# Gated linear attention in a decoder kernel: from one pass over 128 tokens to two chunks of 64 with a carried state

### What is the reference?

```python
def step(S, inp):
    qt, kt, vt, gt = inp
    S = S * jnp.exp(gt)[..., None] + kt[..., None] * vt[..., None, :]
    yt = jnp.einsum('bhk,bhkv->bhv', qt, S)
    return (S, yt)
...
q = (x @ Wq.T).reshape(b, l, H, K) * K ** (-0.5)
k = (x @ Wk.T).reshape(b, l, H, K)
v = (x @ Wv.T).reshape(b, l, H, V)
g = jax.nn.log_sigmoid(x @ Wg.T).reshape(b, l, H, K)
y, final_state = _gla_recurrence(q, k, v, g)
o = _layernorm(y, gamma, beta) @ Wo.T
```

### What was edited?

- **Two chunks.** The 128 tokens of a sequence are cut into two chunks of 64. Scores are made within a chunk only: `kt` is 128 x 512 instead of 128 x 1024, each score matmul has 64 columns of weights instead of 128 and still moves 128 columns, and the two chunks' outputs lie on the two halves of the partitions of one bank.
- **Carried state.** What the first chunk gives to the second goes through a state: the keys of the first chunk, decayed to its end, are transposed (`turn_k`) and multiplied with the values (`states`), the product is masked to its heads, and one matmul per unit (`carried`) multiplies it with the decayed queries.
- **Values as weights.** The product with the values is turned around: the values of one head, padded to 32 columns, are the weights on 64 rows, and `att` moves through in 64 columns; four groups of 32 columns are addressed in turn, with even and odd heads summed in the same place. That makes 16 such matmuls a unit. The result is features by tokens and is copied by ScalarE (`heads`) and transposed back (`turn_y`).
- **Order.** The front work of the next group is cut into eight pieces, one after each unit's scores, and the closing work is done in pairs of sequences, some units later. The loop over groups is unrolled. The score banks, `k_feat`, `q_feat`, the values and the states have two buffers each. The norms are applied by ScalarE instead of VectorE, and the merge of the statistics has fewer steps that wait for one another.

```diff
@@ TensorE
+            def turn_k(x):
+                pe.wait_ge(k_used, x * KD + KD)
+                for h in range(2):
+                    pe.wait_ge(q_used, x * KD + (h + 1))
+                    for j in (2 * h, 2 * h + 1):
+                        for k in range(KD):
+                            col = P * (KD * (j % 2) + k)
+                            last = nc.tensor.transpose(bank_f[h][0:CH, col:col + P], k_end[:, k, j, :], g.ident[:])
+                    last.then_inc(keT_ps, 1)
...
+            def states(x):
...
+                    for j in (2 * h, 2 * h + 1):
+                        for k in range(KD):
+                            col = P * (KD * (j % 2) + k)
+                            values = v_pad[x % 2][0:CH, j, GH * k:GH * k + GH, :].rearrange(
+                                "p (n two) (e c) -> p n (two e) c", two=2, e=2)[:, :, 0:4:3, :]
+                            last = nc.tensor.matmul(bank_f[h][:, col:col + P].rearrange("p (n e c) -> p n e c", e=2, c=HK),
+                                                    ke_tok[:, j, k, :], values, start=True, stop=True)
+                    last.then_inc(state_ps, 1)
+
+            front = {0: turn_x, 1: lambda x: project(x, "g", g_ps, None, KD), 3: project_v,
+                     4: lambda x: project(x, "k", k_ps, v_ready, 2), 5: lambda x: project(x, "q", q_ps, k_used, KD),
+                     6: turn_k, 7: states}
+
+            def scores(u):
+                pe.wait_ge(qbd_ready, u + 1)
+                pe.wait_ge(kt_ready, u + 1)
+                if u >= 2:
+                    pe.wait_ge(att_ready, u - 1)
+                for b in range(CB):
+                    for c in range(2):
+                        last = nc.tensor.matmul(bank_s[u % 2][CH * c:CH * c + CH, b], kt[:, u % 2, b, CH * c:CH * c + CH],
+                                                qbd[:, u % 2, CB * c + b], start=True, stop=True)
+                last.then_inc(s_ps, 1)
+
+            def chunk(u, c):
+                x, j, k = u // UNITS, u % UNITS // KD, u % KD
+                tok = slice(CH * c, CH * c + CH)
+                for h in (*range(0, GH, 2), *range(1, GH, 2)):
+                    rows = slice(2 * HK * (h // 2), 2 * HK * (h // 2 + 1))
+                    last = nc.tensor.matmul(bank_h[u % 2][rows, tok], v_pad[x % 2][tok, j, GH * k + h, :],
+                                            att[tok, u % 2, h].rearrange("p n t -> p (n t)"),
+                                            start=(c == 0 and h % 2 == 0), stop=(h % 2 == 1))
+                return last
+
+            def carried(u):
+                x, j, k = u // UNITS, u % UNITS // KD, u % KD
+                pe.wait_ge(state_ready, x * 2 + j // 2 + 1)
+                pe.wait_ge(q_used, x * KD + (k + 1))
+                if u >= 2:
+                    pe.wait_ge(heads_ready, u - 1)
+                nc.tensor.matmul(bank_h[u % 2][:, CH:P], state[x % 2][:, KD * j + k, :], q_end[x % 2][:, k, j, :],
+                                 start=True, stop=False).then_inc(carried_ps, 1)
+
+            def second_chunk(u):
+                pe.wait_ge(att_ready, u + 1)
+                pe.wait_ge(v_ready, u // UNITS * 2 + u % UNITS // PAIR + 1)
+                pe.wait_ge(carried_ps, u + 1)
+                chunk(u, 1).then_inc(second_ps, 1)
+
+            def first_chunk(u):
+                pe.wait_ge(second_ps, u + 1)
+                chunk(u, 0).then_inc(heads_ps, 1)
+
+            def turn_y(u):
+                n = u // PAIR
+                pe.wait_ge(heads_ready, u + 1)
+                if u % PAIR == 0 and n >= 2:
+                    pe.wait_ge(added, n - 1)
+                nc.tensor.transpose(bank_y[n % 2][:, u % PAIR // KD, P * (u % KD):P * (u % KD) + P], y_head[:, u % 2, :],
+                                    g.ident[:]).then_inc(y_ps, 1)
+
...
+            def out(n):
+                pe.wait_ge(yT_ready, n + 1)
+                for j in range(2):
+                    for k in range(KD):
+                        last = nc.tensor.matmul(bank_y[n % 2][:, j, :], y_feat[:, k, P * j:P * j + P], w["o"][:, k, :],
...
-            def a(i, u):
-                pe.wait_ge(qbd_ready, i * UNITS + (u + 1))
-                pe.wait_ge(kt_ready, i * UNITS + (u + 1))
-                if u == 0:
-                    pe.wait_ge(v_ready, i * 2 + 2)
-                for h in range(2):
-                    if u >= 2:
-                        pe.wait_ge(att_ready, i * (2 * UNITS) + (2 * (u - 2) + h + 1))
-                    for b in range(NBLK // 2):
-                        blk = NBLK // 2 * h + b
-                        last = nc.tensor.matmul(scores(u, h)[:, b], kt[:, u % 2, blk, :], qbd[:, u % 2, blk],
-                                                start=True, stop=True)
-                    last.then_inc(s_ps, 1)
-
-            def b(i, u):
-                j, k = u // KD, u % KD
-                pe.wait_ge(att_ready, i * (2 * UNITS) + (2 * u + 2))
-                for h in range(GH):
-                    col = P * k + HK * h
-                    last = nc.tensor.matmul(bank_y[j // 2][:, j % 2, col:col + HK],
-                                            att[:, u % 2, h].rearrange("p n t -> p (n t)"),
-                                            v_tok[:, j, col:col + HK], start=True, stop=True)
-                last.then_inc(y_ps, 1)
...
+            def step(u, ahead, s):
+                if u < LAST:
+                    scores(u)
+                n = pair_at(u, PAIR + 4)
+                if n is not None:
+                    out(n)
+                if ahead is not None and s in front:
+                    front[s](ahead)
+                if u < LAST:
+                    carried(u)
+                if 1 <= u < LAST + 1:
+                    second_chunk(u - 1)
+                if 2 <= u < LAST + 2:
+                    turn_y(u - 2)
+                if 1 <= u < LAST + 1:
+                    first_chunk(u - 1)
+                n = pair_at(u, PAIR + 3)
+                if n is not None:
+                    turn_tok(n)
+            steps(step)
@@ ScalarE
+            def ends(x):
+                act.wait_ge(run_ready, 2 * x + 2)
                 for k in range(KD):
+                    for j in range(GROUP):
+                        tok, n = P * j, GROUP * k + j
+                        s_.activation(cross[:, k, j, 0:CH], run[:, k, tok:tok + CH], ACT.Exp, scale=-1.0,
+                                      bias=run[:, k, tok + CH - 1:tok + CH])
+                        last = s_.activation(cross[:, k, j, CH:], run[:, k, tok + CH:tok + P], ACT.Exp,
+                                             bias=neg_end[:, n:n + 1])
+                    last.then_inc(cross_ready, 1)
+
+            def heads(u):
+                act.wait_ge(heads_ps, u + 1)
+                if u >= 2:
+                    act.wait_ge(y_ps, u - 1)
+                s_.copy(y_head[:, u % 2, :], bank_h[u % 2][:, 0:P]).then_inc(heads_ready, 1)
+
...
+            def step(u, ahead, s):
+                n = pair_at(u, PAIR + 4)
+                if n is not None:
+                    y_keep(n)
+                if ahead is not None:
+                    if s == 0:
+                        feats(ahead)
+                    if s == 1:
+                        magnitudes(ahead)
+                    if s == 2:
+                        exps(ahead)
+                        logs(ahead)
+                    if s == 3:
+                        keep_v(ahead)
+                    if s == 5:
+                        ends(ahead)
+                if 1 <= u < LAST + 1:
+                    heads(u - 1)
+                if ahead is not None:
+                    if s == 4:
+                        spread(ahead)
+                    if s == 6:
+                        keep_ke(ahead)
+                n = pair_at(u, PAIR + 3)
+                if n is not None:
+                    y_apply(n)
+                if s == 3 and ahead is not None and ahead + 1 < GROUPS:
+                    norm_apply(ahead + 1)
+            steps(step)
@@ VectorE
+            def take(x, e, ps_ready, sign, whole, end, half, used):
                 for k in range(KD):
+                    dve.wait_ge(ps_ready, x * KD + (k + 1))
+                    dve.wait_ge(decays, x * 3 + sign)
+                    dve.wait_ge(cross_ready, x * KD + (k + 1))
+                    v.scalar_tensor_tensor(out=whole[:, k, :], in0=e[:, k, :], scalar=LIMIT, in1=bank_f[k][:],
+                                           op0=ALU.min, op1=ALU.mult)
+                    v.tensor_tensor(end[:, k], bank_f[k][:].rearrange("p (j t) -> p j t", t=P)[:, :, half],
+                                    cross[:, k, :, half], ALU.mult).then_inc(used, 1)
+
+            def keys(x):
+                if x:
+                    dve.wait_ge(keT_ps, x * 2)
+                take(x, ek, k_ps, 1, k_feat[x % 2], k_end, slice(0, CH), k_used)
...
+            def scale_k(u):
+                x, j, k = u // UNITS, u % UNITS // KD, u % KD
```

(172 more changed lines are left out.)

408 lines of the change are left out of this document (187 added, 221 removed).

### What does the profiler show before the change?

The page is one execution under the profiler, slowest core; times in us unless marked ns, Lnnn a source line. Parts: engine busy times, 40 slices in busy tenths (PEclk is TensorE's granted clock), DMA queues, the critical chain, the costliest instruction groups (busy, mean ns, idle before and its releaser), DMA issues. The chain is left out here.

```text
span 1338.3 us, 16375 instructions
## 1 busy us (share of the span) xinstructions
PE 1112.0 (83%) x5548; PEld 832.2 (62%) x5549; DVE 713.6 (53%) x1516; ACT 296.3 (22%) x601; POOL 293.3 (22%) x332
## 2 busy tenths in 40 slices
PE   4697978773999999994178999579898987799998
PEld 2354545452999999993045655377868675455665
DVE  5785868545222222222887634495866748644322
ACT  2323232210222222220033312203030303211010
POOL 3122232221111111112544200550523320000000
PEclk9887989775999999997579989778898978899999
DMA  6000000005545545453111000300000002100000
GB/s 209 0 1 16 0 16 0 16 27 222 189 165 191 180 173 196 168 185 122 47 48 41 6 1 0 136 1 1 0 0 0 0 0 95 32 1 16 16 16 16
DMA packets 30586, 85.32 MB, mean 64 GB/s; under 512 B 5329, under 2 KB 18642, under 8 KB 23762
## 3 DMA queue, kind: packets, MB, share of 16 engines
q1 hardware_dynamic: 27090, 75.37, 15.9%
q0 software_dynamic: 3456, 9.44, 2.1%
HBM read 75.49 MB, written 9.31 MB: 63 GB/s over the span
## 5 line engine op out<-in xcount | busy, mean ns | idle before, releaser
L979 PEld LDWEIGHTS e_bank_u<-e_x_feat,e_w 128*128 128x128 f32 x1248 | 148.3, 195 | 4.3 <-issue 1.3
L979 PE MATMUL e_bank_u<-e_x_feat,e_w 128*128 128x128 f32 x1248 | 148.8, 279 | 1.8 <-ACT e_x_feat L1003 1.8
L990 PE MATMUL e_bank_o<-moe_w,e_h_feat 128*128 x624 | 141.3, 380 | 0.6 <-DVE e_y_tok L1082 0.6
L990 PEld LDWEIGHTS e_bank_o<-moe_w,e_h_feat 128*128 128x128 f32 x624 | 115.8, 191 | 14.9 <-issue 1.0
L1074 DVE SCALAR_TENSOR_TENSOR e_h_feat<-e_tanh,e_bank_u 128x512 f32<-128x512 f32 x78 | 53.6, 687 | 129.6 <-ACT e_tanh L1011 129.6
L1011 ACT ACTIVATE e_tanh<-e_bank_u 128x512 f32<-128x512 f32 x78 | 46.6, 597 | 214.6 <-PE e_bank_u L979 214.6
L941 POOL DMA_INDIRECT e_x_tok<-xm_rows,e_slot_token x40 | 37.9, 947 | 243.2 <-PE e_bank_x L968 235.5
L1580 POOL TENSOR_TENSOR g_qbd<-g_q_feat,g_head 128x1024 f32<-128x1024 f32 x32 | 72.9, 2283 | 57.5 <-DVE g_q_feat L1770 37.3
L304 PE MATMUL bank_a<-h_feat,win 128*128 128x512 f32 x144 | 74.8, 666 | 10.9 <-DVE gate L612 8.6
L1638 PEld LDWEIGHTS g_bank_y<-g_v_tok,g_att 128*128 128x128 f32 x512 | 66.5, 209 | 2.9 <-issue 2.9
L1082 DVE COPY e_y_tok<-e_bank_o 128x256 f32<-128x256 f32 x39 | 16.5, 424 | 95.5 <-PE e_bank_o L990 95.5
(11 more groups left out here) (367 smaller groups left out, 1881.2 us busy)
## 6 DMA issues: line engine op xcount, KB each, us to landing
e_w<-in_moe_w SPq DMA_DIRECT2D x39, 1024.0 KB, 4.9
moe_w<-in_moe_w SPq DMA_DIRECT2D x8, 1024.0 KB, 8.9
slot_out<-e_y_tok SPq DMA_DIRECT2D x39, 128.0 KB, 1.9
moe_w<-in_ffn_w SPq DMA_DIRECT2D x3, 1024.0 KB, 9.3
xm_rows<-xm_tok SPq DMA_DIRECT2D x4, 512.0 KB, 2.9
k_v_feat<-in_ctx_feat SPq DMA_DIRECT2D x4, 512.0 KB, 4.3
s_w<-in_switch_w SPq DMA_DIRECT2D x2, 1024.0 KB
c_c_tok<-in_ctx SPq DMA_DIRECT2D x4, 512.0 KB, 4.0
```

Of the source, the lines that this page charges most:

```text
L979: last = nc.tensor.matmul(bank_u[b][n][:, f, :], w1[b][:, k, P * (HALF * n + f):P * (HALF * n + f + 1)], x_feat[:, b, k, :], start=(k == 0 ...
L990: last = nc.tensor.matmul(bank_o[1 - b][:], h_feat[:, 1 - b, f, :], w2[:, bass.ds(e, 1), f, :].rearrange("p a d -> p (a d)"), start=(f == ...
```

### What were the times without the change?

| | us |
|---|---|
| median of 3 runs | 1341.74 (1339.62 to 1352.96) |
| the profiled execution's own time | 1340.09 |
| span of the profile | 1338.3 |
| TensorE busy (matmul) | 1112.0, 83% |
| VectorE busy | 713.6, 53% |
| ScalarE busy | 296.3, 22% |
| GpSimd busy | 293.3, 22% |
| mean granted TensorE clock | 0.897 |

### What happened to the run time?

The edit cost 1.0% of the run time.

The changed kernel took 1355.08 us (median of 4 runs, 1352.53 to 1357.88), against 1340.68 us for the kernel before (4 runs, 1335.41 to 1352.96). The ratio is 1.0102 with a 95% interval of 1.0062 to 1.0141: about 1% slower, where 1322 us had been forecast.

A forecast was written before the change was run, and what follows sets the result against it. TensorE was taken to bound the stage; units minus 22 us, turned keys and states plus 11, fuller mixing minus 12, longer first front and six-step tail plus 3: minus 20, near 1322 us, 8 times in 10 between 1288 and 1350.

The forecast's parts named there:

- The units: TensorE's score and value work per unit: 3.58 us falls to about 2.9, over 32 units minus 22 us.
- the value part: Value product within a unit: 32 narrow-weight instructions at 0.03 to 0.04 us each, 1.0 to 1.3 us for 1.71.
- the carried product, the transpose and the changes between groupings: Extra TensorE work within each unit, said to add 0.6 to 0.8 us.
- Turned keys and states: 24 added TensorE instructions a group at about 0.11 us, plus 11 us in all.
- The fuller mixing: Across three group boundaries: takes back a third of waits and half-clock loss, about 4 us a group, minus 12 us.
- the longer start and the tail: Stage's two ends: the longer first front and the six-step tail give back 3 us.
- The rival named in the prediction: Slower side: narrow matmuls don't overlap, in-order chain stops TensorE every group; 35 to 40 us over, near 1360 us; chance 0.13.
- narrow matmuls that don't overlap: Half of the rival, in the units: 0.06 us a matmul, plus 0.9 us a unit.
- the chain: Half of the rival: in-order sums, exponentials, keys and queries stop TensorE in every group, keeping it longer at half clock.

### Why was the prediction wrong?

**The units: right in kind, too small.** The prediction said that matmuls on separate halves or quarters of the array's columns overlap, and took a unit (one sequence, half of the features) from 3.58 us down to about 2.9. It measured 2.36 us: the value part takes 0.022 us an instruction where 0.03 to 0.04 had been estimated, 0.7 us for 1.0 to 1.3, and the carried product, the transpose and the changes between groupings take 0.62 us, the lower end of the 0.6 to 0.8 given them. The units save 39 us, not 22.

**Turned keys and states: right.** They were priced at 11 us. At the full clock they take 2.9 us in each group with front work and, with a 0.7 us wait, 3.8 in the start, 12.5 us in all.

**The step that failed: "The fuller mixing should take back a third of the waits and half-clock loss", put at minus 12 us.** It was derived from no dependency in the program, only from the idea that spread work leaves fewer holes. The waits and the half clock grew instead. The stage got 12.0 us longer; with 39.0 for the units taken out, and 10.1 for the longer start and 8.6 for the turned keys and states of the three later fronts counted, 12.0 + 39.0 - 10.1 - 8.6 = 32 us more waiting and half clock than before are left. So this one term was 44 us off, and the units' extra 17 us hid part of it: the size of the miss in the total is partly luck. By the distances between scores 22 of the 32 us stand in the three groups that carry front work and 10 in the last group and the closing tail; but the changed kernel closes one group fewer in the first stretch and one more in the second, some 5 us, so the waits and the half clock account for about 27 and 5.

**The main cause of the measured outcome** is the order on two in-order engines. In each group with front work TensorE stops for 6.1 us before the q projection, because ScalarE's exponentials stand behind a copy that itself waits for TensorE's k projection, and for 3.3 us before the transposes of the keys, because VectorE takes the queries only behind a mask whose scores are not made. Much of the work behind the waits then runs at half the clock. With those pieces moved ahead of the copy and the mask, and the same work done, the kernel took 1309.0 us, 2.1% under the kernel before (ratio 0.979) and 3.1% under the change. Moving the pieces ahead of the copy alone gave 1337.5 us, ahead of the mask alone 1323.0 us. With both, the stage took 235.7 us, 31.6 under the kernel before. The same sum as above, 39.0 for the units less 12.5 for turned keys and states and 6.3 for the rest of the longer start, leaves minus 11 us for waits and half clock. So the minus 12 of the prediction was about what the mixing can give, but not in the order in which the program had the pieces. The sixteen small exponentials were not the main reason: made as two (without the shift of their exponent) they gave a wait of 4.75 us for 6.14.

**How the loss divides.** With the waits kept and filled with matmuls that nothing reads, the kernel took 1331.9 us and the stage 23 us less; one group read in full ran at a clock of 1.00 and lasted 56.0 us for 65.0. So the half clock (1.2 GHz) costs 8 to 9 us a group, nearly as much as the two waits themselves (9.5 us). The kernel before lost one wait of 2.6 us and, behind it, 14.4 us at a clock of 0.55, by my estimate from these two 6.5 us, in each group. The difference, some 8 us a group, is most of the 27. The clock did not fall because the matmuls are narrow: in the filled group they ran at full speed. The Trainium skill, TensorE: Matmul & The Clock Gate, section Why this matters for your kernels, advises against idle gaps between bursts of matmuls, since the clock goes back to half. This case agrees: 0.79 in the group with its two gaps, 1.00 with the same gaps filled. The wait that mattered most was the shorter, second one: with it removed and the 6.1 us wait left in place, the 15.5 us behind it ran at 1.00, while with the first shortened and the 3.3 us wait left, 18.7 us ran at 0.54.

**The start.** The prediction gave 3 us to the longer start and the tail together. The first scores came 10.1 us later behind the stage before, 6.3 us of it beyond the first turned keys and states (3.8). Constants that VectorE and GpSimd make ahead of the first norm are the one part: moving them behind it brought the first scores 3.5 us nearer. The sixteen small exponentials are the other: made as two they brought the first scores 2.7 us nearer; the first q projection then waited 2.63 us for 4.02. If the two add, they come to the whole of the 6.3. That the four projections now share one pair of banks, so that each waits for the one before to be read, is in the program; what it costs by itself was not tested.

**The rival named in the prediction** was right in one half: the chain of exponentials, keys and queries did stop TensorE in every group with half the clock behind it. It was priced near 1360 us, and 1355.1 came. But 29 of its 35 to 40 us were for narrow matmuls that don't overlap, which is wrong, and only 6 to 11 for the chain, where waits and half clock came out 44 us over that sum. So the price fitted by cancellation, which is luck, and a chance of 0.13 was low for a mechanism that the order of the program already contained.

**What stays open.** The last group and the tail are as long as before (45.7 us for 45.6), though their units save 10 us. Some 5 us of that is the closing of a group that moved there. In the tail the closing steps wait for each other for 9.1 us, where the waits of the kernel before came to 6.7. What the rest is was not tested; with both moves made, the last group and the tail were still 44.3 us. No run reordered the kernel before, so how much of its own wait and slow stretch could be had without the chunks is not known either.

### What carries over to other kernels?

When work is spread over the steps of an in-order pipeline, write down for each engine what stands directly ahead of each spread piece, and what that waits for: a piece whose inputs are ready is still late if it stands behind an instruction that waits for the very engine it is to feed. Put the pieces on the longest chain first in their step, the copies and masks with a step to spare behind them. And price a wait of TensorE with the half clock that may follow it: here a group lost 9.5 us waiting and 8 to 9 us to the clock.

### What did the runs show of the hardware?

- Sixteen float32 matmul instructions with weights of 64 rows x 32 columns, sent to four column groups in turn with 64 moving columns, start within 0.36 us at the full clock, 0.022 us each; sixteen with weights 64 columns wide in two alternating halves and 128 moving columns start within 1.03 us. With weights 128 columns wide and 16 moving columns sixteen took 1.71 us.
- Two waits of TensorE close together did not act alike. Behind the 6.1 us wait the q projection (6.3 us) ran at a mean of 0.57 and the next 5.5 us at 1.00; behind the 3.3 us wait that followed, 18.5 us ran at 0.54. With the first wait cut to 2.41 us the q projection still ran at a mean of 0.69, and the 18.7 us behind the second at 0.54.
- Two small copies on VectorE (64x64) took 2.80 us while GpSimd cleared the padded values, and 0.39 us with GpSimd idle. With the clearing moved (846.61 to 850.15 us), an instruction of four columns on VectorE ran from 847.12 to 850.17 us, where it took 0.17 us before.
